# A graph kernel's opening: batch 0 gathers 15 rows and picks ten neighbours by rank, one maximum moves to layer 1, and the plain copy of the features goes

## The chip, the cores and the metric

One Trainium2 chip, one of its cores. The metric is the device time of one launch in microseconds (us), the median of several runs. A core has five engines with a queue each: PE (TensorE, matrix products), DVE (VectorE), ACT (ScalarE), POOL (GpSimd) and SP (SyncE, which issues most DMAs). They wait for each other through semaphores.

## The reference

For each of 8 graphs, x is 1024 x 128 (float32) and adj 1024 x 1024 (int32, symmetric, about 1.6% ones, the diagonal set). Four layers follow each other, each added to x:

```python
h = maximum(layernorm(x), 0)
# layer 0: maximum over the first S=25 neighbours (lowest index), then a linear map
idx  = the first 25 columns of each row of adj that are set
agg  = h[idx].max(axis=2)          # also max with 0 where the degree is <= 25
x    = x + relu(concat([h, agg]) @ W0 + b0)
# layers 1, 2 (4 heads), 3: graph attention
h    = maximum(layernorm(x), 0);  wh = h @ W (+ b)
e    = leaky_relu(s1[:, None] + s2[None, :], 0.2), masked by adj
x    = x + softmax(e) @ wh         # layer 1 with elu around the product
```

The output is x after the four layers.

## The kernel before, in words

A batch is one graph; T = 8 tiles of 128 nodes. The program has an opening and then eight turns, one for each batch: the turns of batches 0 to 5 are a hardware loop, those of 6 and 7 stand behind it. The turn of batch b finishes layer 0 of b, runs layers 1 to 3 of b, and beside that prepares layer 0 of batch b + 1 (and starts b + 2). The opening does for batch 0, and partly 1, what the turns do for the next batch, and builds the tables of all eight batches.

**Layer 0's maximum.** For each node tile PE turns the mask (`turn_mask`, L1168 on), multiplies it with triangular matrices (`rank`, two tiles at a time, four rounds) so that ranks of neighbours come out, and ACT keeps them (`keep_rank`, L990). `mark_near` on DVE marks the first 25. The neighbours are then found in groups: four consecutive rows form a set of four, and a table in DRAM (`h0_table`) holds the maximum of h over each of the 16 subsets of each set. `make_codes` (PE) and `list_sets` (DVE, L515 to L538) give 24 table rows per node, of which POOL gathers FIRST = 23 with one indirect DMA for each (`gather`, L431 to L442); `take_maximum` (DVE, L547 to L565) reduces them, in 3 slots of `gathered`: a gather of tile t waits for `gather_free`, so for the maximum of tile t - 3. The first 23 neighbours lie in at most 23 sets. The other two neighbours, 24th and 25th, are selected by rank: `pick` (DVE, L588) makes a one-hot matrix from the ranks, `unit` (PE, L1207) multiplies it with h, which is split in three bfloat16 parts (`part_high`, `part_remainder`, `part_middle`, `part_last`), 24 matmuls of 512 columns each, and `fold` (DVE, L598) takes the maximum into aggT. There are NP = 2 neighbours x 2 halves = 4 units a batch. `join` adds the gathered part. With 23 gathered, a gather and 4 units cover 25 neighbours.

**Tables.** `table_stats` and `invert` (DVE) give mean and variance, `norm_sets` (ACT, L1123) writes the single rows of each set, `build_sets` (DVE, L567 to L585) the other subsets, and `store_table` (SP, L354 to L362) sends them to DRAM: two DMAs for the table and four for a second tensor, `h0_plain`, with the features alone. x_next (the three parts come from it) and h (for layer 0's linear map) are loaded from `h0_plain`. The statistics of all batches stand in `cols`.

**What sets the order.** Every engine's queue is in the order of its program text; nothing passes a waiting instruction. For the opening that order is written out by hand for each engine (SP L364 to L401, POOL L445 to L452, DVE L884 to L956, ACT L1139 to L1163, PE L1431 to L1487). In the turns it comes from small tables keyed by (layer, i), i being the node tile of the attention in progress (L99 to L107): MAXIMA says which tile's maximum of the next batch is taken ahead of pair i, LISTS the lists, RANKS, TURNS and CODES the rest. MAXIMA in the kernel before puts tile 1 of the next batch at (2, 0): layer 2, i = 0.

In the attention, ACT makes rough edge weights (L1025), DVE masks them (L668 to L682), PE multiplies (L1389 to L1402), ACT scales the halves (L1087), and DVE finishes two tiles of nodes at every odd i (L785 to L808), in layer 1 with the ELU (L799 to L827). After the pair i = 7 DVE computes the norm of the second half, ACT writes h from it (L966), and PE turns it and starts the next layer. The update of xc that closes layer 0 is L845, one for each half of the nodes.

## Time and profile before

| what | value |
|---|---|
| runs shown | 2307.21, 2311.41, 2311.01 us; median 2311.01 |
| profiled execution, its own time | 2302.79 us |
| its span in the profile | 2301.1 us |
| mean granted clock of TensorE | 0.786 |
| busy in the span | PE 1498.1, DVE 1588.8, ACT 1053.9, POOL 1584.8 us |
| DMA queues | software (gathers) 96.56 MB, hardware (SP) 75.84 MB |

How to read it: busy time does not add to the span, as engines wait for each other. Times in rows are microseconds from the start of the span; "x8" is a count of merged instructions, and in square brackets stands the idle time of the engine just before, with what ended it. L560 is line 560 of the kernel before. The granted clock is a share of TensorE's 2.4 GHz.

### The profile page before, as it was taken

What the parts mean: (1) busy time and instruction counts of PE and PEld (TensorE: products, weight loads), DVE (VectorE), ACT (ScalarE), POOL (GpSimd) and SP (SyncE); (2) the same over time, 40 slices, a digit from 0 to 9 for tenths busy, and PEclk for the clock granted to TensorE, in tenths of its full rate; (3) what the DMA queues carried; (4) which work ended last, traced back from release to release, by engine and by line L of the source; (5) the groups of instructions that cost most, each with busy time, mean ns of one, the idle gap of its engine ahead of it and who ended that gap; (6) DMA issues with size and microseconds to landing.
All of it is one profiled execution on the core that took longest, in us unless ns stands there. A gap on an engine that the chain in (4) does not pass through costs nothing.

```text
span 2301.1 us, 50800 instructions
## 1 busy us (share of the span) xinstructions
PE 1498.1 (65%) x19639; PEld 1195.9 (52%) x19669; DVE 1588.8 (69%) x4005; ACT 1053.9 (46%) x2129; POOL 1584.8 (69%) x1486
## 2 busy tenths in 40 slices
PE   1314566875768766875768766875768766873676
PEld 1212344764646644764646644754546644762565
DVE  5345468766787668766787668766787668764664
ACT  2321245544475245543475245543474345533463
POOL 3777777777787777777777777777777777772000
PEclk8556768977788768987789778987788778976787
DMA  5665342244322433234323442134312432231000
GB/s 179 188 203 158 78 95 68 45 78 86 87 49 60 89 95 68 42 79 89 86 48 61 88 96 67 42 79 90 86 47 60 86 94 51 44 63 24 1 3 10
DMA packets 104990, 175.96 MB, mean 76 GB/s; under 512 B 27283, under 2 KB 68885, under 8 KB 102677
## 3 DMA queue, kind: packets, MB, share of 16 engines
q0 software_dynamic: 47104, 96.56, 22.5%
q1 hardware_dynamic: 57620, 75.84, 10.0%
q8 instruction: 169, 2.77, 0.5%
q14 instruction: 97, 0.79, 0.1%
HBM read 147.13 MB, written 25.17 MB: 75 GB/s over the span
## 4 chain that ended last, share of the span: by engine, by line
PE 35%; DVE 31%; issue 13%; ACT 12%; POOL 5%; DMA 3%; SPq 1%; DVEq 0%; ACTq 0%; POOLq 0%
PE ps_acc L1389 10%; ACT edges L1025 5%; POOL gathered L438 5%; PE ps_s L1189 4%; DVE edges L668 3%; PE ps_acc L1335 3%; PE ps_acc L1397 3%; PE ps_x L1299 3%; DVE part L744 2%; DVE edges L680 2%; PE ps_s L1214 2%; DMA adj_in<-in_adj_dram 2%; PE ps_acc L1402 2%; ACT cols L1087 2%; DVE top L531 2%
## 5 line engine op out<-in xcount | busy, mean ns | idle before, releaser
L438 POOL DMA_INDIRECT gathered<-h_table,index x1472 | 1582.3, 1075 | 504.2 <-issue 446.2
L1389 PE MATMUL ps_acc<-part,edges 128*128 128x129 bf16 x6144 | 447.8, 237 | 188.9 <-DVE edges L671 188.9
L1389 PEld LDWEIGHTS ps_acc<-part,edges 128*128 128x128 bf16 x6144 | 406.7, 106 | 222.5 <-DVE edges L671 179.7
L1397 PE MATMUL ps_acc<-part,edges 128*128 128x66 bf16 x6144 | 311.7, 198 | 124.5 <-DVE edges L680 115.1
L1087 ACT ACTIVATE cols<-ps_acc,t_neg 128x33 f32<-128x33 f32 (+1 forms) x384 | 126.9, 337 | 560.4 <-PE ps_acc L1389 385.9
L1397 PEld LDWEIGHTS ps_acc<-part,edges 128*128 128x128 bf16 x6144 | 273.9, 101 | 143.8 <-DVE edges L680 85.4
L1402 PE MATMUL ps_acc<-npart,mask 128*128 128x66 bf16 x3072 | 274.1, 201 | 0.0
L1025 ACT ACTIVATE edges<-ps_x,s_steep 128x1024 bf16<-128x1024 f32 x224 | 235.8, 1118 | 54.5 <-PE ps_x L1299 40.7
L560 DVE TENSOR_TENSOR gathered<-gathered 128x1408 f32<-128x1408 f32 (+1 forms) x128 | 164.8, 1288 | 28.3 <-DMA gathered<-h_table,index 26.1
L966 ACT ACTIVATE h<-xc,shift,rstd 128x128 f32<-128x128 f32 x192 | 79.0, 483 | 225.6 <-DVE shift L481 225.1
L1402 PEld LDWEIGHTS ps_acc<-npart,mask 128*128 128x128 bf16 x3072 | 171.0, 101 | 0.0
L680 DVE TENSOR_TENSOR edges<-edges,mask 128x1024 bf16<-128x1024 bf16 x224 | 143.4, 687 | 32.3 <-ACT edges L1025 26.5
L1214 PE MATMUL ps_s<-edges,h_part 128*128 128x512 bf16 x553 | 141.0, 417 | 16.4 <-DVE edges L595 12.2
L1189 PE MATMUL ps_s<-near,minus_one 128*128 128x256 bf16 x700 | 116.5, 302 | 47.1 <-ACT ranks L998 47.1
L785 DVE TENSOR_TENSOR cols<-cols 128x258 f32<-128x258 f32 (+1 forms) x128 | 46.1, 360 | 144.0 <-ACT cols L1087 121.9
L1025 ACT ACTIVATE edges<-ps_s,s_steep 128x1024 bf16<-128x1024 f32 x128 | 137.7, 1208 | 0.0
L1227 PE MATMUL ps_x<-ident,h 128*128 128x128 f32 x256 | 66.7, 335 | 104.5 <-ACT h L966 101.3
L1087 ACT ACTIVATE cols<-ps_acc,t_pos 128x33 f32<-128x33 f32 (+1 forms) x384 | 126.5, 336 | 0.0
L983 ACT ACTIVATE near<-ps_mask 128x1024 bf16<-128x1024 bf16 x64 | 66.0, 1031 | 120.0 <-PE ps_mask L1177 114.0
L1189 PEld LDWEIGHTS ps_s<-near,minus_one 128*128 128x128 bf16 x700 | 74.0, 108 | 62.9 <-issue 49.1
L1214 PEld LDWEIGHTS ps_s<-edges,h_part 128*128 128x128 bf16 x576 | 59.2, 106 | 90.2 <-issue 38.1
L1227 PEld LDWEIGHTS ps_x<-ident,h 128*128 128x128 f32 x256 | 35.5, 151 | 132.5 <-ACT h L966 92.4
(155 smaller groups left out, 2582.5 us busy)
## 6 DMA issues: line engine op xcount, KB each, us to landing
adj_in<-in_adj_dram SPq DMA_DIRECT2D x64, 512.0 KB
gathered<-h_table,index POOLq DMA_INDIRECT x1472
h_table<-edges SPq DMA_DIRECT2D x16, 1024.0 KB, 6.4
edges<-in_x_dram SPq DMA_DIRECT2D x8, 512.0 KB, 7.7
h_plain<-edges SPq DMA_DIRECT2D x32, 128.0 KB, 7.2
x_next<-h_plain SPq DMA_DIRECT2D x8, 512.0 KB, 4.1
h<-h_plain SPq DMA_DIRECT2D x8, 512.0 KB, 4.3
x_next<-in_x_dram SPq DMA_DIRECT2D x8, 512.0 KB
```

The lines of the kernel that those rows point to most:

```text
L438: nc.gpsimd.indirect_dma_start(out=gathered[:, t % SLOTS, k * C:(k + 1) * C], out_offset=None, in_=rows, in_offset=bass.IndirectOffsetOnAx ...
L560: step(nc.vector.tensor_tensor(rows[:, 0:pairs, :], rows[:, 0:pairs, :], rows[:, left - pairs:left, :], ALU.max))
L680: ins = nc.vector.tensor_tensor(edges[:, g, t, :], edges[:, g, t, :], mask[:, t, :], ALU.min)
L966: nc.scalar.activation(dst[:, t, :], src[:, t, :], ACT.Relu, bias=shift[:, k, t:t + 1], scale=rstd[:, k, t:t + 1]).then_inc(h_ready, 1)
L1025: nc.scalar.activation(edges[:, g, t, :], s1_row(k).rearrange("p a n -> p (a n)"), ACT.Relu, bias=s2_steep[:, at:at + 1], scale=STEEP).the ...
L1087: ins = nc.scalar.activation(halves[:, i % 4, s, g * D1:(g + 1) * D1], acc[:, g, s, :], ACT.Copy, scale=e[:, at:at + 1])
L1189: ins = nc.tensor.matmul(dst[:, r % 2, j % 2 * 2 * P:(j % 2 + 1) * 2 * P].rearrange("p (t n) -> p t n", t=2), minus_one[:, 0:1].to_broadca ...
L1214: ins = nc.tensor.matmul(unit_out[u], h0_part[:, k, j, :], one_hots[half][:, u % 2, j, :], start=(j == k == 0), stop=(j == T - 1 and k == 2))
L1227: ins = nc.tensor.transpose(ps_x[:, half, t % 4 * P:(t % 4 + 1) * P], src[:, t, :], ident[:, :])
L1389: ins = nc.tensor.matmul(acc[:, side * D1:(side + 1) * D1], edges[:, 2 * side, j, t * P:(t + 1) * P], part[:, k, at:at + D1], start=(j == ...
L1397: nc.tensor.matmul(acc[:, g * 2 * D1:(g + 1) * 2 * D1], edges[:, g0 + g, j, t * P:(t + 1) * P], part[:, k, at:at + 2 * D1], start=(j == g ...
L1402: ins = nc.tensor.matmul(acc_v[:, :, 1, :], mask[:, j, t * P:(t + 1) * P], npart[:, k, at:at + HG * D1].rearrange("p (h d) -> p h d", h=HG ...
```

## The change

Five things change:

- Batch 0 gathers FIRST_0 = 15 rows instead of 23, and ten neighbours are selected by rank: 20 units instead of 4, in 2 banks of `ps_acc`, with one-hot matrices in `part` and `cols`, which are free in the opening; the statistics move from `cols` to `wh`. Batches 1 to 7 keep 23 and 4.
- The written order of the opening is new on every engine, so that units, folds and picks run among the lists, maxima and table builds. The statistics of batches 1 to 7 are taken one by one, and x is loaded batch by batch.
- MAXIMA: tile 1 of the next batch moves from (2, 0) to (1, 7).
- The copy `h0_plain` goes, with its four stores for each batch. x_next and h are loaded from the single rows in the table, four DMAs each, one for each position in a set.
- A memset of the unused rows of one slot, and counts of semaphores that fit the new numbers.

```diff
+FIRST_0 = 15
-    MAXIMA = {(1, 2): 0, (2, 0): 1, (2, 3): 2, (2, 7): 3, (2, 14): 4, (3, 1): 5, (3, 7): 6}
+    MAXIMA = {(1, 2): 0, (1, 7): 1, (2, 3): 2, (2, 7): 3, (2, 14): 4, (3, 1): 5, (3, 7): 6}
-    STORES = [QUAD] + [2 + QUAD] * (B - 1)
+    STORES = [0] + [2] * (B - 1)
-    plain = nc.dram_tensor("h0_plain", (B, N, C), F32).ap()
+    set_rows = table.rearrange("(b t q r) c -> b q t r c", t=T, q=P // QUAD, r=SETS)
@@ SP
+            def load_alone(dst, b, done):
+                for k in range(QUAD):
+                    sp.dma_start(dst[k::QUAD, :, :], set_rows[b, :, :, alone_row(k), :]).then_inc(done, 16)
...
-                for k in range(QUAD):
-                    sp.dma_start(plain_quads[b, :, :, k, :], sets[:, b % 2, :, alone_row(k), :])\
-                      .then_inc(table_stored[b], 16)
...
+            load_all(0)
+            load_adj(0, 0)
+            load_all(1)
             load_adj(0, 1)
+            load_all(2)
             load_adj(0, 2)
             store_table(0)
             load_adj(0, 3)
...
+            load_part(0)
+            load_all(3)
             load_adj(0, 4)
+            load_all(4)
             load_adj(0, 5)
+            for b in (5, 6, 7):
+                load_all(b)
+            load_adj(0, 6)
+            load_alone(h, 0, h0_loaded)
+            load_adj(0, 7)
+            load_x(0)
+            load_adj(1, 0)
             for b in (1, 2):
                 store_table(b)
+            load_adj(1, 1)
             for b in (3, 4, 5):
                 store_table(b)
+            load_adj(1, 2)
+            store_table(6)
+            load_adj(1, 3)
+            store_table(7)
+            load_adj(1, 4)
@@ POOL
-                for k in range(FIRST):
+                for k in range(FIRST_0 if b == 0 else FIRST):
@@ DVE
+            def fold_pick(u):
+                fold(0, u)
+                if u + 2 < NU_0:
+                    pick(0, u + 2)
...
+            stats_of(0)
             invert(meanvar_all[:, 0:1], rstd_all[:, 0:1], shift_all[:, 0:1])
+            stats_of(1)
             build_sets(0)
...
+            near_tiles(0, 0, 1)
+            list_sets(0, 0)
+            weights()
+            list_sets(0, 1)
+            part_remainder(0)
+            stats_of(2)
+            part_last(0)
+            near_tiles(0, 2, 3)
+            pick(0, 0)
+            list_sets(0, 2)
+            pick(0, 1)
+            list_sets(0, 3)
+            fold_pick(0)
+            stats_of(3)
+            fold_pick(1)
+            stats_of(4)
+            near_tiles(0, 4, 5)
+            fold_pick(2)
+            take_maximum(0, 0)
+            list_sets(0, 4)
+            fold_pick(3)
+            stats_of(5, 6)
+            fold_pick(4)
+            stats_of(7)
             invert(meanvar_all[:, 1:B], rstd_all[:, 1:B], shift_all[:, 1:B])
+            fold_pick(5)
+            take_maximum(0, 1)
+            list_sets(0, 5)
+            near_tiles(0, 6, 7)
+            fold_pick(6)
+            build_sets(1)
...
+            fold_pick(13)
+            take_maximum(0, 4)
+            fold_pick(14)
+            build_sets(6)
+            fold_pick(15)
+            next_rows()
+            near_tiles(1, 0, 1)
+            list_sets(1, 0)
+            fold_pick(16)
+            take_maximum(0, 5)
+            fold_pick(17)
+            build_sets(7)
+            for u in range(18, NU_0):
+                fold_pick(u)
+            for pair in (2, 3):
+                bring_forward(0, pair)
+            join(0, 0)
+            take_maximum(0, 6)
+            list_sets(1, 1)
@@ ACT
+            keep_ranks(0, 4)
+            norm_sets(1)
+            for t in (6, 7):
+                keep_mask(0, t)
+                cast_mask((t + 1) // T, (t + 1) % T)
+            norm_sets(2)
+            keep_ranks(0, 6)
+            norm_sets(3)
+            norm_sets(4)
             for half in range(2):
                 keep_turned(0, 0, half, hT)
+            norm_sets(5)
+            keep_mask(1, 0)
+            cast_mask(1, 1)
+            norm_sets(6)
+            keep_mask(1, 1)
+            cast_mask(1, 2)
             keep_ranks(1, 0)
+            norm_sets(7)
@@ PE
+            units_0(2)
+            make_codes(0, 4)
+            units_0(3)
+            make_codes(0, 5)
+            turn_mask(0, 6)
+            units_0(4)
+            turn_mask(0, 7)
+            units_0(5)
+            rank_pair(0, 6, ps_s)
+            make_codes(0, 6)
+            units_0(6, 7, 8)
+            units_0(9)
+            make_codes(0, 7)
+            units_0(10, 11)
             turn_early(0, 0)
             turn_early(0, 1)
+            units_0(12)
             turn_agg(0, 0)
             turn_mask(1, 0)
+            units_0(13)
             turn_mask(1, 1)
+            rank_pair(1, 0, ps_s)
+            units_0(14, 15)
+            make_codes(1, 0)
+            units_0(*range(16, NU_0))
             turn_mask(1, 2)
             pe.wait_ge(rank_kept, 2 * T + 4)
             sage_bias()
             sage_h(0)
             make_codes(1, 1)
```

## Rows read from the trace of the kernel before

**Rows 1.** The page: chain shares (part 4); a DMA's landing (part 6).

```profile
PE 35%; DVE 31%; issue 13%; ACT 12%; POOL 5%; DMA 3%; SPq 1%; DVEq 0%; ACTq 0%; POOLq 0%
...
x_next<-h_plain SPq DMA_DIRECT2D x8, 512.0 KB, 4.1
```

**Rows 2.** Windows: PE, PEld, DVE, ACT, POOL busy; clock; DMA; GB/s.

```profile
0.00:266.00 266.00, 84.94 (x515) 55.70 (x517) 131.15 (x345) 64.89 (x114) 179.32 (x186) 0.66 0.58 170
...
292.00:552.00 260.00, 184.59 (x2455) 148.40 (x2457) 191.57 (x476) 128.30 (x258) 202.08 (x188) 0.80 0.36 73
```

**Rows 3.** Window of POOL's gathers of batch 0, same columns.

```profile
36.00:281.00 245.00, 188.17 (x184) 0.60 0.55 154
```

**Rows 4.** Timeline of DVE, 280 to 300 us.

```profile
284.05 2.62 DVE L560 TENSOR_TENSOR gathered<-gathered 128x1408 f32<-128x1408 f32 x2 [13.24 <-DMA gathered<-h_table,index]
...
292.29 0.69 DVE L845 SCALAR_TENSOR_TENSOR xc<-ps_s,x_next 128x512 f32<-128x512 f32 x1 [2.17 <-PE ps_s L1246]
```

**Rows 5.** Timeline of PE, 205 to 235 us: units.

```profile
212.63 7.16 PE L1214 MATMUL ps_s<-edges,h_part 128*128 128x512 bf16 x23 [12.18 <-DVE edges L595]
...
219.63 5.34 PE L1214 MATMUL ps_acc<-edges,h_part 128*128 128x512 bf16 x24
```

**Rows 6.** Timeline of DVE, same stretch: fold, pick, maximum.

```profile
225.01 0.69 DVE L607 TENSOR_TENSOR aggT<-aggT,ps_acc 128x512 f32<-128x512 f32 x1 [3.12 <-PE ps_acc L1214]
...
225.61 1.22 DVE L595 TENSOR_SCALAR edges<-ranks 128x4096 bf16<-128x4096 f16 x1
...
226.75 2.61 DVE L560 TENSOR_TENSOR gathered<-gathered 128x1408 f32<-128x1408 f32 x2
...
229.39 1.47 DVE L564 TENSOR_REDUCE agg<-gathered 128x128 f32<-128x768 f32 x1
```

**Rows 7.** The chain by time (start, us, what): adjacency loads.

```profile
7.38 9.13 DMA adj_in<-in_adj_dram
...
17.62 3.62 DMA adj_in<-in_adj_dram
...
101.80 11.18 DMA adj_in<-in_adj_dram
```

**Rows 8.** Timeline of POOL: first, fourth and last of six waits.

```profile
406.63 1.27 POOL L438 DMA_INDIRECT gathered<-h_table,index  x1 [1.23 <-DVE agg L564]
...
1444.05 1.27 POOL L438 DMA_INDIRECT gathered<-h_table,index  x1 [7.02 <-DVE agg L564]
...
1959.62 1.26 POOL L438 DMA_INDIRECT gathered<-h_table,index  x1 [1.22 <-DVE agg L564]
```

**Rows 9.** Timeline of DVE: the last turn's wait for a gather.

```profile
2093.35 2.62 DVE L560 TENSOR_TENSOR gathered<-gathered 128x1408 f32<-128x1408 f32 x2 [10.95 <-DMA gathered<-h_table,index]
```

**Rows 10.** The chain in order of time, turn 1, layer 1 to 2.

```profile
617.52 0.44 DVE codes L525
...
621.03 0.44 DVE cols L785
...
628.35 1.26 ACT h L966 x3
...
661.75 1.80 PE ps_x L1299 x4
```

**Rows 11.** Timeline of DVE: its next idle time in layer 2.

```profile
671.67 0.69 DVE L680 TENSOR_TENSOR edges<-edges,mask 128x1024 bf16<-128x1024 bf16 x1 [2.32 <-issue]
```

**Rows 12.** Windows of PE ahead of layers 2 and 3.

```profile
629.00:637.00 8.00, 7.29 (x31) 1.00 0.30 54
...
724.00:733.00 9.00, 8.61 (x25) 0.62 0.47 111
```

**Rows 13.** Timeline of SP, ACT: copy stores, x_next's load, use.

```profile
29.78 4.97 SPq L361 DMA_DIRECT2D h_plain<-edges  x4
...
553.02 0.40 SPq L323 DMA_DIRECT2D x_next<-h_plain  x1
...
559.71 1.05 ACT L1007 ACTIVATE h_part<-x_next 128x1024 bf16<-128x1024 f32 x1
```

More of the change, by code:

```diff
@@ L240, in graph_layers @@
         weights_ready = sem("weights_ready")
-        all_loaded = [sem("first_loaded"), sem("others_loaded")]
+        all_loaded = [sem(f"all_loaded{b}") for b in range(B)]
         x_loaded = sem("x_loaded")
@@ L315, in load_adj @@
                 sp.dma_start(adj_in[:, :], adj_v[b, t]).then_inc(adj_loaded, 16)
-            def table_rows(b):
-                return plain[b].rearrange("(t p) c -> p t c", p=P)
+            def load_alone(dst, b, done):
+                for k in range(QUAD):
+                    sp.dma_start(dst[k::QUAD, :, :], set_rows[b, :, :, alone_row(k), :]).then_inc(done, 16)
             def load_part(b):
-                first = isinstance(b, int) and b == 0
-                sp.wait_ge(table_stored[0 if first else B - 1], STORES[0 if first else B - 1] * 16)
-                sp.dma_start(x_next[:, :, :], table_rows(b)).then_inc(part_loaded, 16)
+                if is_first(b):
+                    for half in range(2):
+                        sp.wait_ge(rows_stored[half], 16)
+                else:
+                    sp.wait_ge(table_stored[B - 1], STORES[B - 1] * 16)
+                load_alone(x_next, b, part_loaded)
             def load_x(b):
@@ L612, in join @@
                 at = slice(half * 512, (half + 1) * 512)
-                dve.wait_ge(unit_used, b * NU + (half + 1) * NP)
+                n = NP_0 if is_first(b) else NP
+                dve.wait_ge(unit_used, units(b, (half + 1) * n))
                 dve.wait_ge(agg_ps, 2 * b + half + 1)
@@ new lines, in _ @@
+            build_sets(2)
+            fold_pick(8)
+            take_maximum(0, 2)
+            list_sets(0, 6)
+            fold_pick(9)
+            build_sets(3)
+            for pair in (0, 1):
+                bring_forward(0, pair)
+            fold_pick(10)
+            take_maximum(0, 3)
+            list_sets(0, 7)
+            fold_pick(11)
+            build_sets(4)
+            fold_pick(12)
+            build_sets(5)
+            fold_pick(13)
+            take_maximum(0, 4)
+            fold_pick(14)
@@ L935, in _ @@
                 dve.wait_ge(table_stored[b], STORES[b] * 16)
-            pick(0, 0)
-            pick(0, 1)
-            for u in range(NU):
-                fold(0, u)
-                if u + 2 < NU:
-                    pick(0, u + 2)
-                if u == 1:
-                    take_maximum(0, 4)
-            for pair in range(T // 2):
-                bring_forward(0, pair)
-            join(0, 0)
-            take_maximum(0, 5)
-            next_rows()
-            for t in range(2):
-                mark_near(1, t)
@@ L1429, in turn, with prepare_weights, rank_pair, units_0 @@
                     make_codes(*at)
+            def prepare_weights():
+                pe.wait_ge(weights_in, 16 * (11 + 2 * HM))
+                for n, l in enumerate((1, 3)):
+                    nc.tensor.transpose(ps_x[:, n, 0:C], wr[l][:, 0:C], ident[:, :]).then_inc(wprep_ps, 1)
+                    pe.wait_ge(wprep_sb, n + 1)
+                    nc.tensor.matmul(ps_wa[n][:, 0:2], w_turned[n], aggT[:, 2 * l:2 * l + 2],
+                                     start=True, stop=True).then_inc(wprep_ps, 1)
+                block_diag = aggT[:, 16:16 + 2 * HM]
+                nc.tensor.matmul(ps_wa[2][:, 0:2 * HM], hT[:, 0:C], block_diag, start=True, stop=True)
+                nc.tensor.matmul(ps_wa[2][0:1, 64:64 + 2 * HM], b2_col[:, 0:1], block_diag, start=True, stop=True)
+                pe.wait_ge(wprep_sb, 1)
+                nc.tensor.transpose(ps_x[:, 0, 0:C], hT[:, 0:C], ident[:, :]).then_inc(wprep_ps, 1)
+                pe.wait_ge(wprep_sb, 3)
+                nc.tensor.matmul(ps_x[:, 1, 0:C + 3 * HM], one[0:1, 0:1].to_broadcast([1, P]), b2_row[:, :], start=True, stop=True)\
+                  .then_inc(wprep_ps, 1)
+            def rank_pair(b, t, src):
+                for r in range(4):
+                    rank(b, t, r, src)
+            def units_0(*us):
+                for u in us:
+                    unit(0, u)
             pe.wait_ge(diag_ready, 3)
@@ L1457, in _ @@
-            for t in range(2, T, 2):
-                turn_mask(0, t)
-                turn_mask(0, t + 1)
-                for r in range(4):
-                    rank(0, t, r, ps_s)
-                make_codes(0, t)
-                make_codes(0, t + 1)
-            pe.wait_ge(weights_ready, 3)
+            turn_mask(0, 2)
+            turn_mask(0, 3)
+            pe.wait_ge(weights_ready, 3)
+            rank_pair(0, 2, ps_s)
+            make_codes(0, 2)
+            turn_mask(0, 4)
+            units_0(0)
```

229 lines of the change are left out of this document (102 added, 127 removed).

## The prediction

> **What bounds the kernel now.** I read the page, then windows, waits and the timeline. The chain that ended last [rows 1] spreads over PE, DVE and ACT: no engine is the bound, a chain of hand-overs is. The windows [rows 2] give three stretches: an opening that computes the aggregates of batch 0 and the tables of all batches, with DVE at 131 and PE at 85 of 266 us, then eight turns, of which one (292 to 552) is 260 us long with DVE at 192 and PE at 185, and a tail. In the opening POOL is the steady engine: its 184 gathers take 36 to 281 us, 245/184 = 1.33 us each [rows 3]. In turn 0 the second update of xc, which closes layer 0, stands at 292.29; on the way to it DVE waited 13.24 us for the last gathered tile [rows 4]. So the opening ends on gathers, and so does the last turn (a wait of 10.95 us [rows 9]). In between POOL waits for DVE once in most turns, at tile 4 of the next batch, six times between 406.63 and 1959.62, 1.2 to 7.0 us each [rows 8]: that is the wait for the second maximum. It costs nothing inside the turns, because the next turn does not wait for the tile it delays, except at the end.
>
> The change has three parts that pull differently: the opening, the place of one maximum in seven turns, and the copy.
>
> **The opening.** Gathers go from 184 to 120: 120 x 1.33 = 159 us instead of 245. In exchange batch 0 has 20 one-hot units instead of 4. One unit is 24 matmuls of 512 columns: 5.34 us at the full clock, 7.16 for 23 of them where PE had stood idle [rows 5]. Sixteen more are 85 us at the better rate. DVE pays 1.22 for a pick and 0.69 for a fold [rows 6]: 16 x 1.91 = 31 us. A maximum over 23 rows is 2.61 + 1.47 = 4.1 us [rows 6]; over 15 rows it handles 1408 instead of 2176 elements in the pairs and 512 instead of 768 in the reduction, so 1.7 + 1.0 = 2.7, seven times 1.4 less: -10. DVE therefore goes from 131 to about 152 us, PE from 85 to 170, both below 266; neither sum decides, the order does, so I walked it.
>
> The steps, with the durations of the rows: the adjacency tile 1 no longer stands behind seven x loads (9.13 us; 3.62 for a tile alone [rows 7]), so the first index comes near 31 us instead of 36.8. The weight step follows and ends near 36; ranks of the second pair and the three parts of h0 are there at 55. Units 0 to 4, interleaved with lists 2 to 4 (3.5 us each, as from the codes at 617.52 to the pair at 621.03 [rows 10]), run to 96. Then comes a stall that is written into the order: PE turns mask 7 ahead of unit 5; that needs ACT's keep_mask(0, 6), which stands behind norm_sets(1), which needs DVE's inversion for batches 1 to 7, after the last statistics, at about 104. After it ACT writes eight tiles, keeps the mask and casts the next (an estimate of 5 us), PE turns mask 7 at 110, and unit 5, which starts after a long idle time, takes 7.2: it ends near 118 and not 102. From 118 to 178 DVE has eight folds and eight picks (15), three maxima (8), three lists and the marks (12), five table builds and two mask passes. A build handles 2816 elements, at the 1.2 ns of the maximum's pair passes (2.61 us for 2176 [rows 6]) 3.4 us, so 17 for five. That is 52, with some 8 for hand-overs to PE 60. A gather waits for its slot there: tile 4 for the maximum of tile 1 at 123, tile 5 for 148, tile 6 for 164, tile 7 for 183 to 190; with 15 x 1.33 = 20 us each the last tile is in by 215. A second stall: the rank rounds of pair (1, 0) on ACT stand behind cast_mask(1, 2), whose load SP issues only behind store_table(5); such a load took 11.18 us behind a store [rows 7]. Table 5 is built near 180, so the load lands near 191, and four rank rounds follow. That puts units 14 to 19, six times 5.3 with a fold and a pick of DVE or another task between most of them, at 197 to 235; bias, features and the list (1, 1) stand behind them, the first update of xc near 250 and the second some 15 us later, with no wait for a gather: 265 against 292.29. **The opening gives 27 us.** The bounds: if every stall that I named vanished and PE stayed at the full clock, DVE's 152 us from 45 us on would put the second update at 220 (72 gained); if ten of the twenty units ran at half rate, 49 us would be added and the opening lose 22. I take the walk, since both stalls are in the program text; 8 us of it are for units that start after PE stood idle.
>
> **The second maximum** moves from layer 2, i = 0, to layer 1, i = 7, in the seven turns with a next batch. Where it stood it was hidden: in turn 1 it ran behind the edges that PE waited for; the chain went on through PE at 661.75 and not through DVE [rows 10], and DVE was idle for 2.32 us ahead of 671.67 [rows 11]. Removing it there gives 0; at most those 4.1 us, if ACT's next step waited for DVE, which no row shows. Where it goes, DVE is the chain: codes at 617.52, then the pair of i = 7 at 621.03 with no idle time ahead of it, the ELU, the norm, and ACT's h at 628.35 [rows 10]. Queued behind the new maximum are that pair, the ELU addition and the norm; ACT waits for the shift, PE for h. The chain itself goes through the list of 617.52 to the pair, so DVE is late there already and has no slack for another operation: 4.1 us in each of seven turns, **29 us lost**. The lower bound is 0 (none of it on the chain), the upper one is set by PE's clock, below.
>
> What it frees is POOL: tile 4 starts up to 7 us earlier, and POOL then waits for the next list instead. In the last turn the wait of 10.95 us should shrink to nearly nothing: the update then needs only what the norm, the maximum and the turn take. **11 us gained**, bounds 4 and 11.
>
> The granted clock is 1.00 between 629 and 637 us, where the unit in front keeps PE busy, and 0.62 between 724 and 733, where PE stood idle for 4 us before the same kind of step [rows 12]. With the maximum ahead, h comes at 632.4 while the unit still ends near 629, so PE stands idle for some 3 us before layer 2. I take no loss in the sum. By the Trainium skill, "TensorE: Matmul & The Clock Gate", Part 1, the throttled clock is the default and activity releases it; by that the gap speaks against the change, and the sum would go to that of the second rival.
>
> **The copy.** 32 stores of 128 KB and their SP issues go, all off the chain except in the opening's queue, where the walk has them; taken alone I give them 0 to 5 us inside the 27. Each load of x_next and h becomes four loads with every fourth partition. x_next is asked for at 553.02 and used by ACT at 559.71 [rows 13]; such a load landed 4.1 us after its issue [rows 1]. Three more issues at 0.40 each put the landing at 558.5, still ahead. Cost 0; if they take 1.24 us each, as the four stores of the copy did (4.97 us, same rows), the landing is at 560.8, 1 us late in each of seven turns, 7.
>
> **Sum.** -27 + 29 - 11 = -9. The profiled execution took 2302.79 us (span 2301.1), so it would become about 2294; the median of the runs shown is 2311.01, and the same 9 us off give 2302.
>
> **Rivals.** First, the opening stays bound by PE at the lower clock. For it: the granted clock there is 0.66 on average [rows 2]. Against it: consecutive units reach the full rate within the first of them [rows 5]. Then -27 turns into +22 and the total is 2311 + 22 + 29 - 11 = 2351. Second, the side slower than before: the maximum at layer 1, i = 7, costs more than itself, because PE idles ahead of layer 2 and runs its wh and s1 matmuls at half rate, 3 to 4 us more a turn. Price 4.1 + 3.5 = 7.6 x 7 = 53; with 27 and 11 gained, 2326. It decides as soon as PE's gap lowers the clock in front of layer 2. Third, the maximum is hidden after all: -27 - 11 = -38, 2273. Fourth, the walk is too pessimistic by 20 to 40 us, because tasks overlap that I put in a row: 2272. Fifth, the change does not free POOL and 11 us stay: then 2313, no change.
>
> **How the numbers follow.** A difference below about 0.2%, 4.6 us, can't be told from none. The forecast 0.35; PE at low clock in the opening 0.05; the dear maximum 0.17; hidden maximum 0.10; shorter opening 0.18; gains and losses that cancel, the fifth case among them, 0.15. The forecast case itself spreads over 2290 to 2313: 0.27 of it is faster, 0.07 within, 0.01 slower; of the cancelling case 0.11 is within and 0.04 slower. Faster 0.27 + 0.10 + 0.18 = 0.55; within 0.2% 0.07 + 0.11 = 0.18; slower 0.01 + 0.05 + 0.17 + 0.04 = 0.27. The range, 2266 to 2327, takes in the hidden maximum, the shorter opening and the dear maximum, and leaves out the first rival and the far ends.
>
> **What would show it.** In the profile after: first gather near 31 us and 120 of them for batch 0; first update of xc near 250 and the second 15 us later with no wait for a gather; a gap on PE between units 4 and 5 of some 13 us ahead of turn_mask; turns of 263 to 264 us instead of 259, with the pair of i = 7 directly behind the reduction of the second maximum; no POOL wait at tile 4; the last turn's wait for the gather gone. I am wrong if the turns keep 259 us, if they reach 267 and more with a granted clock below 1.00 in front of layer 2, or if the second update of xc lies outside 245 to 285.

## The result, and the profile of the kernel after

The changed kernel takes 2301.47 us (median of seven runs, 2293.55 to 2306.93) against 2311.01 for the kernel before in the same comparison (2306.74 to 2312.08): a ratio of 0.9963, 95% interval 0.9949 to 0.9977. It is faster by 5 to 12 us. The two profiled executions don't show that difference: 2302.73 after (span 2301.0) and 2302.79 before (span 2301.1). The execution profiled before stood 8 below its median, the one after 1 above. So the profiles say where time moved, and the medians how much is left.

The line that closes the opening and each turn is the second update of xc. The kernel before has it at 292.29 [rows 4] and, by the same line, 2101.58 in turn 7. DVE's timeline of the kernel after, of the opening's end and of the last turn (start, duration, what, idle time before it and what ended that):

```profile
240.41 0.69 DVE L884 SCALAR_TENSOR_TENSOR xc<-ps_s,x_next 128x512 f32<-128x512 f32 x1 [0.31 <-issue]
...
256.05 0.69 DVE L884 SCALAR_TENSOR_TENSOR xc<-ps_s,x_next 128x512 f32<-128x512 f32 x1 [1.25 <-PE ps_s L1344]
...
2091.61 2.62 DVE L596 TENSOR_TENSOR gathered<-gathered 128x1408 f32<-128x1408 f32 x2
...
2099.84 0.69 DVE L884 SCALAR_TENSOR_TENSOR xc<-ps_s,x_next 128x512 f32<-128x512 f32 x1 [2.17 <-PE ps_s L1344]
```

The last maximum has no bracket: the wait of 10.95 us for the gather [rows 9] is gone. From the sixteen rows of that line in each profile come the periods:

| stretch, us | before | after | difference | in the prediction |
|---|---|---|---|---|
| start to the second update of turn 0 | 292.29 | 256.05 | -36.2 | -27 |
| to that of turn 6 (six turns) | 1553.0 | 1594.1 | +41.0 | +24.6 |
| to that of turn 7 | 256.3 | 249.7 | -6.5 | -6.9 (4.1 less 11) |
| to the end | 199.5 | 201.2 | +1.6 | 0 |
| sum | 2301.1 | 2301.0 | -0.1 | -9 |

Turns 0 to 4 take 266.1 to 266.4 us, against 258.6 to 260.4 before; turn 5 takes 262.9 against 255.4. The page of the kernel after (chain shares; the queue of the gathers: packets, MB, share), then two of its windows (columns as in [rows 2]):

```profile
PE 37%; DVE 30%; issue 13%; ACT 11%; POOL 6%; DMA 2%; SPq 1%; DVEq 0%; ACTq 0%; POOLq 0%
...
q0 software_dynamic: 45056, 92.36, 19.1%
```

```profile
0.00:230.00 230.00, 159.13 (x819) 83.14 (x833) 142.51 (x361) 61.63 (x110) 136.44 (x134) 0.82 0.46 158
256.00:522.40 266.40, 188.43 (x2454) 150.55 (x2457) 192.59 (x476) 128.91 (x258) 203.02 (x190) 0.81 0.33 72
```

The chain is as mixed as before [rows 1], with 2 points more on PE; the queue moves 92.36 MB where it had 96.56, the 64 gathers less. In the opening PE has 159 us of work where it had 85, at a clock of 0.82 on average and not 0.66. A turn has the same work as in [rows 2], PE 4 us more and DVE 1, in 6.4 us more time.

**The opening.** It follows the walk of the prediction, and both stalls stand at their places; a part of the second has another cause. Timelines of POOL (first gather), PE (the two stalls), ACT and DVE:

```profile
28.83 1.10 POOL L476 DMA_INDIRECT gathered<-h_table,index  x1 [24.92 <-issue]
```

```profile
89.17 7.03 PE L1312 MATMUL ps_acc<-part,h_part 128*128 128x512 bf16 x24
108.75 1.04 PE L1273 MATMUL ps_mask<-ident_bf,adj_bf 128*128 128x128 bf16 x8 [12.55 <-ACT adj_bf L1055]
...
184.50 0.40 PE L1285 MATMUL ps_s<-near,before 128*128 128x256 bf16 x1 [6.50 <-ACT near L1063]
...
190.18 1.01 PE L1285 MATMUL ps_s<-near,minus_one 128*128 128x256 bf16 x4 [3.36 <-ACT ranks L1080]
```

```profile
103.65 3.19 ACT L1215 ACTIVATE edges<-edges,wh 128x128 f32<-128x128 f32 x8 [27.97 <-DVE wh L519]
106.74 1.00 ACT L1063 ACTIVATE near<-ps_mask 128x1024 bf16<-128x1024 bf16 x1
...
180.36 3.18 ACT L1215 ACTIVATE edges<-edges,wh 128x128 f32<-128x128 f32 x8 [5.97 <-DMA h_table<-edges]
...
188.49 1.06 ACT L1055 ACTIVATE adj_bf<-adj_in 128x1024 bf16<-128x1024 int32 x1 [4.04 <-DMA adj_in<-in_adj_dram]
```

```profile
200.84 0.69 DVE L645 TENSOR_TENSOR aggT<-aggT,ps_acc 128x512 f32<-128x512 f32 x1 [17.43 <-PE ps_acc L1312]
```

PE stands idle for 12.55 us ahead of the turn of mask 7. That turn needs ACT's mask of tile 6 and its cast of tile 7 (adj_bf), and both stand behind ACT's tiles of batch 1, which waited 27.97 us for DVE's inversion. The second stall, ahead of units 14 to 19, has two parts on PE, 6.50 and 3.36 us; DVE stands idle for 17.43 us there. The second part is the one that the prediction names: ACT's rank rounds stand behind a cast that waits 4.04 us for its adjacency tile. The first and longer part is another: ACT's mask of tile (1, 1) stands behind `norm_sets(6)`, which waits 5.97 us until an earlier table has been stored. Units 14 to 19 start at 195.7 and the last ends at 231. The first update follows 9 us later.

**The end of layer 1** in turn 1, timeline of DVE, then of PE, then three windows (PE, PEld, DVE, ACT, POOL busy, clock, DMA share, GB/s):

```profile
592.62 2.61 DVE L596 TENSOR_TENSOR gathered<-gathered 128x1408 f32<-128x1408 f32 x2
595.26 1.46 DVE L600 TENSOR_REDUCE agg<-gathered 128x128 f32<-128x768 f32 x1
596.63 0.42 DVE L824 TENSOR_TENSOR cols<-cols 128x258 f32<-128x258 f32 x1
...
614.70 0.28 DVE L739 TENSOR_REDUCE top_row<-ps_small 4x1 f32<-4x128 f32 x1 [2.23 <-PE ps_small L1441]
```

```profile
604.20 1.63 PE L1325 MATMUL ps_x<-ident,h 128*128 128x128 f32 x4 [3.28 <-ACT h L1046]
605.62 4.84 PE L1433 MATMUL ps_acc<-wr,hT 128*128 128x140 f32 x16
```

```profile
599.50:603.50 4.00, 1.42 (x7) 0.45 (x5) 3.45 (x20) 0.49 (x2) 3.08 (x4) 1.00 0.20 55
603.50:612.50 9.00, 8.19 (x24) 5.68 (x25) 6.90 (x16) 4.47 (x13) 7.17 (x7) 0.62 0.18 50
605.50:611.50 6.00, 6.00 (x19) 4.70 (x20) 4.09 (x8) 2.83 (x9) 4.78 (x5) 0.50 0.20 53
```

The pair of i = 7 stands directly behind the maximum, with no idle time: DVE is the chain, as the prediction had it. What it had not is the second part. PE has been idle for 3.28 us when the features of layer 2 come, and the next 9 us run at a mean clock of 0.62, where the kernel before had 1.00 [rows 12]; for six of them it is 0.50, the lower of the clock's two levels (1.2 GHz). Counted from the turn's second update, the pair comes 5.3 us later than before (74.2 against 68.9; 1.3 of it is older, from the start of layer 1, the other 4.0 are the maximum), and layer 2's `top_row` (a short step of DVE behind PE's first products of layer 2) 7.5 later (92.25 against 84.78). The clock's part is not the same in every turn. From the start of PE's features to `top_row` it takes 10.4 to 10.7 us in five of the seven turns, and 9.2 in turns 2 and 6, where the clock behind the gap is 0.81. The window of turn 2:

```profile
869.50:878.50 9.00, 8.05 (x27) 5.22 (x28) 6.92 (x16) 5.02 (x14) 6.99 (x7) 0.81 0.17 49
```

### The profile page after: what moved, and what is told of

The parts are those of the page before. It is cut to its first block, busy times and chain, and to the rows that moved or that the text cites. A ratio compares the mean times of both kernels' runs of the same rounds, so it can differ in the third digit from the quotient of the medians.

```text
span 2301.0 us, 51683 instructions
## 1 busy us (share of the span) xinstructions
PE 1601.7 (70%) x20012; PEld 1239.5 (54%) x20053; DVE 1614.5 (70%) x4038; ACT 1059.4 (46%) x2129; POOL 1513.5 (66%) x1422
## 3 DMA queue, kind: packets, MB, share of 16 engines
q0 software_dynamic: 45056, 92.36, 19.1%
## 4 chain that ended last, share of the span: by engine, by line
PE 37%; DVE 30%; issue 13%; ACT 11%; POOL 6%; DMA 2%; SPq 1%; DVEq 0%; ACTq 0%; POOLq 0%
PE ps_acc L1487 11%; POOL gathered L476 6%; ACT edges L1107 5%; PE ps_acc L1433 4%; PE ps_s L1285 4%; PE ps_acc L1312 4%; DVE edges L707 3%; PE ps_acc L1495 3%; PE ps_x L1397 3%; DVE part L783 2%; DVE gathered L596 2%; DVE edges L719 2%; ACT cols L1169 2%; PE ps_acc L1500 2%; PE ps_acc L1285 1%
## 5 line engine op out<-in xcount | busy, mean ns | idle before, releaser
L476 POOL DMA_INDIRECT gathered<-h_table,index x1408 | 1511.0, 1073 | 572.5 <-issue 448.5
L1325 PE MATMUL ps_x<-ident,h 128*128 128x128 f32 x256 | 73.5, 352 | 128.3 <-ACT h L1046 124.4
L596 DVE TENSOR_TENSOR gathered<-gathered 128x768 f32<-128x768 f32 (+3 forms) x128 | 159.2, 1244 | 2.2
L1312 PE MATMUL ps_s<-edges,h_part 128*128 128x512 bf16 x483 | 123.6, 418 | 4.3 <-issue 3.6
L1433 PE MATMUL ps_acc<-wr,hT 128*128 128x131 f32 (+1 forms) x384 | 112.6, 457 | 10.2 <-ACT wh L1128 9.6
L1433 PEld LDWEIGHTS ps_acc<-wr,hT 128*128 128x128 f32 x384 | 89.1, 311 | 28.7 <-ACT wh L1128 26.7
```

The lines of the kernel that those rows point to most:

```text
L476: nc.gpsimd.indirect_dma_start(out=gathered[:, t % SLOTS, k * C:(k + 1) * C], out_offset=None, in_=rows, in_offset=bass.IndirectOffsetOnAx ...
L596: step(nc.vector.tensor_tensor(rows[:, 0:pairs, :], rows[:, 0:pairs, :], rows[:, left - pairs:left, :], ALU.max))
L1312: ins = nc.tensor.matmul(unit_bank(b, u), h0_part[:, k, j, :], one_hot(b, half, u)[:, j, :], start=(j == k == 0), stop=(j == T - 1 and k = ...
L1325: ins = nc.tensor.transpose(ps_x[:, half, t % 4 * P:(t % 4 + 1) * P], src[:, t, :], ident[:, :])
L1433: nc.tensor.matmul(o, hT[:, t * P:(t + 1) * P], wr[layer][:, :], start=True, stop=True)\
```

## The experiments

Times are medians, each beside runs of the kernel before on the same chip (2309.81, 2311.56 and 2308.64 us in the three groups); the ratio is to those, with its 95% interval. To compare: the change as a whole is 0.9963. "Turns" are the periods between second updates in the profile.

### The maximum back where it was, in the changed kernel

```diff
-    MAXIMA = {(1, 2): 0, (1, 7): 1, (2, 3): 2, ...
+    MAXIMA = {(1, 2): 0, (2, 0): 1, (2, 3): 2, ...
```

> The changed kernel with the second maximum back at layer 2, i = 0. Theory: the maximum costs its own 4.1 us on the chain of each turn, and about 1.4 us more because PE then starts layer 2's matmuls after an idle time: turns of 266.2 become 260.7, seven times 5.5 = 38 gained, and the last turn's wait for the gather (11 us) comes back: 2301 - 38 + 11 = 2274, between 2270 and 2280. By the sum of the prediction (4.1 only): 2301 - 29 + 11 = 2283. Rival, the maximum is hidden at (1, 7) and the longer turns come from the four loads that replace the copy: turns stay at 266, total 2301 to 2312.

2267.74 us, ratio 0.9822 (0.9804 to 0.9840): 34 faster than the change, 6 below the number expected. Turns 0 to 4 take 258.7 to 262.1. The last turn (255.3) has the gather wait back. DVE's timeline there, and the windows of PE around the change of layers:

```profile
2055.33 2.62 DVE L596 TENSOR_TENSOR gathered<-gathered 128x1408 f32<-128x1408 f32 x2 [10.69 <-DMA gathered<-h_table,index]
```

```profile
588.60:592.60 4.00, 3.59 (x21) 2.37 (x19) 3.79 (x11) 2.81 (x10) 3.09 (x4) 1.00 0.22 59
592.60:601.60 9.00, 8.24 (x33) 3.97 (x33) 5.88 (x19) 5.68 (x11) 6.87 (x8) 1.00 0.18 47
```

PE is busy for 3.59 of the 4 us, and the stretch behind runs at 1.00. The opening and the copy alone are therefore worth 1.8%, 42 us, and the move of the maximum gives most of it away. The rival that the maximum is hidden falls, and with it the copy as the cause of the longer turns. The six turns still take 5.6 us more in all than before the change (1558.6 against 1553.0), 0.9 a turn; what that is stays open.

### The maximum alone, in the kernel before

```diff
-    MAXIMA = {(1, 2): 0, (2, 0): 1, (2, 3): 2, ...
+    MAXIMA = {(1, 2): 0, (1, 7): 1, (2, 3): 2, ...
```

> The kernel before with nothing changed but the place of the second maximum, (2, 0) to (1, 7). Theory: turns of 259.6 become about 265.1, seven times 5.5 = 38 lost, the last gather wait (10.95 us) goes: 2311 + 38 - 11 = 2338, between 2333 and 2343. By the 4.1 us of the prediction alone 2329. Rival, hidden maximum: 2300 to 2311. The waits of POOL for DVE at tile 4 are gone by every theory but the fifth rival.

2335.41 us, ratio 1.0108 (1.0091 to 1.0125): 26 slower. Turns 0 to 4 take 265.4 to 266.3, as after the whole change, and the last one 249.6. The second window of PE behind layer 1:

```profile
640.10:649.10 9.00, 8.80 (x25) 5.84 (x26) 6.23 (x14) 4.09 (x14) 7.29 (x6) 0.62 0.15 44
```

With the 11 us that the last turn gains, a turn's price is (26 + 11) / 7 = 5.2 us here and (34 + 11) / 7 = 6.4 from the experiment above, and not 4.1. The six turns in the profiles give 6.6 and 5.9.

### PE kept busy up to layer 2

```diff
                             pe.wait_ge(rank_kept, 2 * (b + 1) * T + 12)
+                            pe.wait_ge(part_ready, b + 2)
+                            pe.wait_ge(one_hot_ready, units(b + 1, NP - 1))
+                            for _ in range(14):
+                                nc.tensor.matmul(unit_bank(b + 1, NP - 2), h0_part[:, 0, 0, :],
+                                                 one_hot(b + 1, 0, NP - 2)[:, 0, :], start=True, stop=True)
                             unit(b + 1, NP - 2)
```

> The changed kernel with 14 idle matmuls of 512 columns (results overwritten) ahead of the unit that precedes layer 2, in the seven turns with a next batch, so that PE is busy until the features of layer 2 come. DVE's fold of that unit is 6.5 us later than the unit's end, so it isn't delayed. Theory: of the 6.6 us by which a turn became longer, 4.1 are the maximum itself and 2.5 PE's matmuls at the low clock behind its idle 3.28 us; with PE busy the stretch runs at clock 1.00 and a turn takes 263.7 and not 266.2: seven times 2.5 = 17 gained, total 2284, between 2280 and 2290. Rival, the low clock is not what makes up the rest (another hand-over is): turns stay at 266.2 with the clock at 1.00, total 2301. Rival, the idle matmuls themselves delay layer 2: turns of 267 to 269, 2307 to 2320.

2291.84 us, ratio 0.9934 (0.9909 to 0.9959): 7 us less than the change by the ratios, 10 by the medians, 11 by the profiles; not the 17 expected. PE's timeline and window in turn 2:

```profile
856.94 5.34 PE L1312 MATMUL ps_s<-edges,h_part 128*128 128x512 bf16 x24
862.53 1.48 PE L1325 MATMUL ps_x<-ident,h 128*128 128x128 f32 x4 [0.25 <-ACT h L1046]
```

```profile
862.70:871.70 9.00, 7.66 (x31) 4.17 (x30) 6.60 (x16) 5.59 (x14) 7.17 (x7) 1.00 0.18 46
```

The idle 3.28 us became 0.25 and the clock is 1.00. In turn 1, whose layer 1 ends in step with that of the change within 0.1 us, top_row of layer 2 comes at 90.25 and not 92.25: 2.0 us is the price of the low clock there. From the start of the features to top_row the padded kernel takes 8.4 us in all seven turns, so the price is 2.0 to 2.2 us in five turns of the change and 0.8 in the two where its clock was 0.81. Turns 1 to 3 take 262.7 to 263.7, but turns 0 and 5 are as long as in the change, and turn 4 took 268.8. All seven periods together are 7.3 us shorter, 1 us a turn; the other 4.3 of the profile's 11 are in the opening, which the edit does not touch. The 95% intervals of the two ratios overlap. The kernel with the maximum at i = 6, further down, is the same program as the change and ran on the same chip as this one: it took 2303.96 us, 12 more, and its interval (0.9961 to 0.9990) lies just outside this one's. So work that nobody needs does make the kernel faster, by some 7 us, and the mechanism is shown; of the 2.0 us at its place about a half reaches the end of the turn.

### The maximum behind the norm, list 5 one place later

```diff
-    LISTS = {(1, 0): 3, (1, 6): 4, (2, -1): 5, ...
-    MAXIMA = {(1, 2): 0, (1, 7): 1, (2, 3): 2, ...
+    LISTS = {(1, 0): 3, (1, 6): 4, (2, 0): 5, ...
+    MAXIMA = {(1, 2): 0, (2, -1): 1, (2, 3): 2, ...
```

> The changed kernel with the maximum of tile 1 at the end of layer 1 (behind the norm, where DVE waits for PE anyway) and list 5, which stood there, moved to layer 2, i = 0. Theory: what costs is the place ahead of the pair i = 7, not how early the maximum is; behind the norm it is hidden, POOL is freed nearly as early. Turns of 266.2 become about 260.7 (seven times 5.5 = 38 gained) and the last gather wait stays away: 2263, between 2258 and 2272. Rival, DVE's work anywhere near the change of layers adds to the chain: turns stay at 264 to 266, total 2290 to 2301. Rival, list 5 comes too late and POOL starves: the last turn's gather wait returns with up to 11 us, total 2274.

2261.83 us, ratio 0.9810 (0.9787 to 0.9833): 40 faster than the change. Four turns take 259.3 to 259.8 (turn 4 takes 262.8), and the last (248.3) keeps its gain, though DVE waits 2.50 us for a gather in it. DVE's timeline in turn 1:

```profile
589.10 0.16 DVE L519 SCALAR_TENSOR_TENSOR shift<-meanvar,rstd 128x4 f32<-128x4 f32 x1
590.73 0.69 DVE L642 COPY aggT<-ps_s 128x512 f32<-128x512 f32 x1 [1.47 <-PE ps_s L1312]
...
592.49 2.60 DVE L596 TENSOR_TENSOR gathered<-gathered 128x1408 f32<-128x1408 f32 x2
595.12 1.46 DVE L600 TENSOR_REDUCE agg<-gathered 128x128 f32<-128x768 f32 x1
...
598.43 0.28 DVE L739 TENSOR_REDUCE top_row<-ps_small 4x1 f32<-4x128 f32 x1 [0.28 <-PE ps_small L1441]
```

The shift that ACT needs is out at 589.1, and the maximum runs while ACT and PE make layer 2's first products. It starts 9.5 us later in the turn than in the change (79.7 against 70.2), and POOL never waits for it.

### The maximum at i = 6 and at i = 5

```diff
+    MAXIMA = {(1, 2): 0, (1, 6): 1, (2, 3): 2, ...     first kernel
+    MAXIMA = {(1, 2): 0, (1, 5): 1, (2, 3): 2, ...     second kernel
```

> The changed kernel with the second maximum one place earlier, ahead of i = 6 of layer 1 and not of i = 7. Theory: DVE has no idle time of 1 us or more between 60.7 and 81 us of the turn (it did have 2.4 us ahead of the pair i = 5 and 3.7 ahead of i = 3), so at i = 6 it costs as much as at i = 7: turns of 266, total 2297 to 2304. Rival, only the place directly ahead of the last pair is dear, and one place earlier the delay is absorbed: turns of 260 to 262, total 2262 to 2274.

2303.96 us, ratio 0.9976 (0.9961 to 0.9990); turns 0 to 4 take 266.1 to 266.3 but for one of 269.7. It tells nothing of the theory: with no other work between list 4 and the pair, the order of every engine is that of the change. It is a repeat, and its 0.13% show how far two sets of runs of one program stand apart.

> The changed kernel with the second maximum ahead of the pair i = 5 of layer 1. Theory: DVE waits 2.4 us for ACT there, so 2.4 of the 4.1 us are hidden and the rest arrives at the end of the layer: PE's gap is short enough to keep the clock, turns of 261.5 to 264, total 2268 to 2290. Rival, as dear as at i = 7: turns 266, total 2301. Rival, the gathered tile 1 is not there yet at i = 5 and DVE waits for it: turns of 267 and more, with a wait for the gather in the trace ahead of the maximum.

2277.52 us, ratio 0.9865 (0.9844 to 0.9885); turns 0 to 4 take 262.7 to 263.0, 266.2 once. The place where DVE had waited for ACT takes a part of the maximum: the 2.38 us of idle time ahead of the pair are filled, the rest comes through as the theory says. PE's timeline behind layer 1 of turn 1:

```profile
590.45 6.45 PE L1312 MATMUL ps_s<-edges,h_part 128*128 128x512 bf16 x23 [0.43 <-issue]
596.89 1.48 PE L1325 MATMUL ps_x<-ident,h 128*128 128x128 f32 x4
```

The unit now ends as the features come, with no gap, and the window behind shows the clock at 1.00:

```profile
598.70:607.70 9.00, 7.71 (x32) 4.15 (x32) 6.12 (x17) 4.90 (x14) 7.00 (x7) 1.00 0.19 51
```

A half of the price is saved, the clock's part with it.

### The copy back

```diff
-    STORES = [0] + [2] * (B - 1)
+    STORES = [QUAD] + [2 + QUAD] * (B - 1)
...
-                for k in range(QUAD):
-                    sp.dma_start(dst[k::QUAD, :, :], set_rows[b, :, :, alone_row(k), :]).then_inc(done, 16)
+                sp.dma_start(dst[:, :, :], plain[b].rearrange("(t p) c -> p t c", p=P)).then_inc(done, 16)
...
+                for k in range(QUAD):
+                    sp.dma_start(plain_quads[b, :, :, k, :], sets[:, b % 2, :, alone_row(k), :])\
+                      .then_inc(table_stored[b], 16)
```

> The changed kernel with the plain copy of the features, its four stores a batch and the single loads back. Theory: ACT's wait of 1.2 us for x_next in layer 1 goes, turns of 266.2 become 265.0, seven times 1.2 = 8 gained; in the opening 32 more store issues on SP delay adjacency tiles and cost 0 to 8: 2293 to 2301 in all, turns at 265. Rival, the copy costs nothing in the turns either way: turns stay at 266.2 and the total is 2301 to 2309. Rival, the copy's removal is what shortened the opening: the second update of xc moves from 256 to 265 or more and the total to 2305 or more.

2305.62 us over twelve runs, ratio 0.9983 (0.9970 to 0.9995). Turns 1 to 4 take 266.1 to 266.4, turn 0 takes 264.9: my theory of 1.2 us a turn falls, and the rival that the copy makes no difference in the turns holds. The second update of turn 0 is at 261.4 against 256.05 (249.7 to 257.1 in the seven kernels with the change's opening), so the removal may be worth up to 5 us in the opening; the total (4 us, intervals that overlap) is at the edge of what can be told.

### ACT's first part later in layer 1

```diff
-                if more and layer == 1:
-                    part_high(b + 1)
                 for t in range(T):
                     act.wait_ge(wh_ps, b * 24 + 8 * (layer - 1) + t + 1)
                     nc.scalar.activation(wh[:, t, 0:C + 3 * H], ps_w[t % 2][:, 0:C + 3 * H], ACT.Copy)\
                       .then_inc(wh_sb, 1)
+                if more and layer == 1:
+                    part_high(b + 1)
```

> The changed kernel with ACT's first part of the next batch's features behind the copies of wh in layer 1, not ahead of them. Theory: its wait of 1.17 us for the four loads of x_next and the copy itself are then off the chain: 1.2 to 2 us a turn, seven times, so turns of 264.3 to 265 and a total of 2287 to 2293. Rival, the wait is hidden behind another one: turns stay at 266.2, total 2301.

2299.05 us, ratio 0.9950 (0.9935 to 0.9965): nothing that can be told from the change, and the theory falls. ACT's wait is there all the same. SP's issue and ACT's timeline in the kernel after:

```profile
523.36 3.18 SPq L347 DMA_DIRECT2D x_next<-h_table  x4
```

```profile
531.24 1.06 ACT L1089 ACTIVATE h_part<-x_next 128x1024 bf16<-128x1024 f32 x1 [1.17 <-DMA x_next<-h_table]
```

The four issues take 0.80 us each, and ACT waits 1.17 us, which it did not before [rows 13]. With the part later, layer 2's top_row comes 2.2 us earlier in turn 1, and the lead is still 2.7 us at 207 us of the turn. Then it goes. Windows of PE ahead of the next first update, the change first, then this kernel:

```profile
742.50:762.50 20.00, 20.00 (x292) 19.46 (x290) 10.69 (x26) 6.07 (x14) 7.42 (x8) 1.00 0.33 68
```

```profile
743.50:763.50 20.00, 20.00 (x263) 19.41 (x261) 11.86 (x26) 6.05 (x13) 6.38 (x7) 0.91 0.34 67
```

PE is busy all the time in both, but at a clock of 0.91 and not 1.00, and from list 8 to list 9 this kernel takes 11.3 us where the change takes 9.7. That is 1.6 us of the lead; the other 1.3 had gone just before, where DVE waits 2.13 us for ACT and 0.88 in the change. The turn is 266.3 again. One other turn kept the lead (262.7).

### Twenty units and 23 gathers

```diff
-                for k in range(FIRST_0 if b == 0 else FIRST):
+                for k in range(FIRST):
...
-                left = FIRST_0 if is_first(b) else FIRST
+                left = FIRST
```

The counts in `fetched` follow. 

> The changed kernel in which batch 0 gathers 23 rows again and its maxima take 23, with all twenty units and the new order kept, so that rows 16 to 23 are work done twice. Theory: the opening became shorter because of the 64 gathers less; with them back POOL is the bound from 29 us on, 184 times 1.33 = 245 and its waits of 20 to 39 us for DVE: the second update of xc comes at 290 to 315 and not at 256, total 2335 to 2360. Rival, it is the new order that shortened the opening (earlier first index, loads and stores spread out), POOL has room: second update at 256 to 270, total 2301 to 2315.

2349.19 us, ratio 1.0166 (1.0147 to 1.0184): 48 slower than the change. DVE's timeline:

```profile
289.91 2.62 DVE L596 TENSOR_TENSOR gathered<-gathered 128x1408 f32<-128x1408 f32 x2 [16.73 <-DMA gathered<-h_table,index]
...
298.14 0.69 DVE L884 SCALAR_TENSOR_TENSOR xc<-ps_s,x_next 128x512 f32<-128x512 f32 x1 [2.17 <-PE ps_s L1344]
```

With the new order and all its units, the second update stands at 298.14 behind four waits of DVE for gathers, 52 us in all. So it is the 64 gathers less that shorten the opening. The new order with its twenty units, but without fewer gathers, does not; the new order with only four units was not run.

### ACT's order in the opening

First kernel: `norm_sets(1)` behind the masks of tiles 6 and 7. Second kernel: the second edit as well.

```diff
             keep_ranks(0, 4)
-            norm_sets(1)
             for t in (6, 7):
                 keep_mask(0, t)
                 cast_mask((t + 1) // T, (t + 1) % T)
+            norm_sets(1)
             norm_sets(2)
...
-            norm_sets(5)
             keep_mask(1, 0)
             cast_mask(1, 1)
-            norm_sets(6)
+            norm_sets(5)
             keep_mask(1, 1)
-            cast_mask(1, 2)
             keep_ranks(1, 0)
+            cast_mask(1, 2)
+            norm_sets(6)
             norm_sets(7)
```

> The changed kernel with ACT's norm_sets(1) behind the masks of tiles 6 and 7 in the opening. Theory: PE's idle 12.55 us ahead of turn_mask for tile 7 is there because keep_mask(0, 6) stands behind norm_sets(1) in ACT's queue; without that the stall goes, unit 5 ends some 12 us earlier, and the second update of xc moves from 256 to 243 to 248: total 2288 to 2293. Rival, DVE's inversion or the table builds bound the stretch: the update stays at 253 to 256, total 2298 to 2301.

2287.09 us, ratio 0.9904 (0.9887 to 0.9922): 14 faster than the change. PE's timeline:

```profile
95.80 0.61 PE L1273 MATMUL ps_mask<-ident_bf,adj_bf 128*128 128x128 bf16 x8
96.25 5.34 PE L1312 MATMUL ps_acc<-cols,h_part 128*128 128x512 bf16 x24
```

Unit 5 runs at 96 and not at 110, at the full rate, and the second update comes at 239.79, 16 us earlier. The stall was on the path with all of its length: its 12.55 us and 1.4 for the slower unit behind it make the 14 of the medians.

> As the kernel with norm_sets(1) moved, and besides the rank rounds of pair (1, 0) on ACT ahead of the cast that waits for adjacency tile (1, 2). Theory: the second stall (PE 6.50 us, DVE 17.43 us) shrinks as well, the second update of xc comes 3 to 10 us earlier still, at 235 to 243: total 2280 to 2288. Rival, both stalls hide behind one bound (DVE's own work): the two kernels are within 2 us of each other.

2286.13 us, ratio 0.9896 (0.9879 to 0.9913), second update at 235.70. The edit takes ACT's mask and rank rounds out from behind both of its waits, that for the table's store and that for the adjacency tile. PE's timeline, at the place where 6.50 us stood:

```profile
167.48 0.28 PE L1285 MATMUL ps_s<-near,before 128*128 128x256 bf16 x1 [1.12 <-ACT near L1063]
```

The second part of the stall (3.36 us) is gone. The opening is 4 us shorter in the profile; the medians differ by 1, and the intervals overlap, so its worth in the total stays open.

### All of it together

The swap, the late part and both edits in the opening.

> The changed kernel with all four edits: maximum of tile 1 behind layer 1's norm and list 5 at layer 2, i = 0; the late first part; both moves in the opening. Theory: the gains add, since they lie on different stretches: 38 + 10 + 10 + 6 = 64 off 2301, so 2237, between 2228 and 2252. Rival, the earlier opening is eaten by a wait in the first turn, and the turns go back to a bound of 260: 2250 to 2265.

2233.92 us, ratio 0.9683 (0.9663 to 0.9704): 3.2% below the kernel before and 68 us below the change. Turns 0 to 4 take 257.0 to 259.0, and a turn's window shows the work of one of before [rows 2] in less time, at a clock of 0.82:

```profile
235.50:494.30 258.80, 185.54 (x2457) 148.23 (x2457) 192.09 (x477) 128.57 (x258) 201.29 (x189) 0.82 0.35 74
```

The single gains, 40, 2 and 15 us, make 57 (by the ratios 35, 3 and 15, so 54, against 65 together); why together they give some 11 more was not taken apart.

## Why the prediction was right, and where it was not

The total was forecast at 2302 and is 2301.5, well within its range, and faster was the likeliest side. The number owes much to luck. The opening gave 9 us more than its term, the six turns took 16 more than theirs and the end 2, a net 9 against the forecast. The profiled execution on which the sum was made stood 8 below the median that the sum was set on, and that took them back.

- **The opening, -27.** The mechanism was right: batch 0 is no longer bound by its gathers, and both stalls stand where the walk put them (unit 5 behind a turn of mask at 108.75, predicted 110; units 14 to 19 from 195.7, predicted 197). For the second one that is partly luck: the cause that the walk names gives 3.36 us of it, and 6.50 come from ACT's wait for a table's store, which the walk did not have. The size was short by 9 us: 4 us in the last six units, which ended at 231 and not 235, and 6 in the step from their end to the first update (9 us, where the walk took 15). In seven kernels with the opening of the change the second update came at 249.7 to 257.1, so the term is -35 to -43.
- **The second maximum, +4.1 a turn.** This step failed, by its second sentence: "I take no loss in the sum" for PE's clock. The maximum lies on the chain as said, with 4.0 of its 4.1 us. But PE's gap, forecast at some 3 us, was 3.28, and the next stretch ran at 0.62. The two moves of the maximum put the whole price at 5.2 to 6.4 us a turn by the medians (5.9 and 6.6 in the profiles), where the sum had 4.1. The low clock costs 2.0 to 2.2 us of that at the place itself in five turns and 0.8 in two. The second rival had this mechanism and its place right and priced it at 7.6; its total of 2326 did not come, because the opening gave 9 us more and the price was smaller. That a busy PE holds the clock agrees with the Trainium skill, "TensorE: Matmul & The Clock Gate", Part 1, by which the throttled clock is the default and activity releases it; the padded kernel shows it here with 1.00 against 0.62.
- **What would show it wrong** named turns of 267 and more with a low clock in front of layer 2. The clock is there and the turns take 266.2. The sign to go by was the clock and not the last 0.8 us.
- **The last gather wait, -11.** Right: the last period is 6.5 us shorter with the maximum's own price in it, and the wait is back (10.69 us) as soon as the maximum is where it was.
- **POOL freed.** Right at the point named: none of the waits at tile 4 is left. POOL now waits for the maximum of tile 2 in five turns (1.2 to 5.0 us) and for that of tile 6 at the end of a turn (6.1 us once, then 12.4). No step of DVE waits for a gather in the whole trace, so these waits delay nothing there.
- **The copy, 0, bounded by 1 us a turn.** The four issues take 0.80 us each, between the prediction's 0.40 and 1.24, and ACT does wait 1.2 us at the place named, near the bound. The kernels with the copy back and with the late part show that it mostly does not reach the end of a turn. (With 0.40 us an issue the prediction's own terms give 558.3, not 558.5; nothing hangs on it.)
- **Profile and median.** The sum of -9 was made against the profiled execution and set on the median. By the two profiles it is -0.1, by the medians -9.5. In the three groups of experiments the kernel before stood at 2308.6 to 2311.6 while its profiled execution had 2302.8. The forecast of 2294 for a profiled execution missed by 9.

## What to carry to other kernels

Ask of a moved operation not only what it costs on its own engine but how long the next engine then stands idle, and read the granted clock behind that gap: here 4.1 us of DVE work became 5.2 to 6.4. The place next to the chain decides, not the amount of work: a few instructions later, behind the value that the others wait for, the same maximum was hidden, and POOL did not wait for it there either. When a hand-written order shows a stall that one queue's order explains, undo it first; one moved line gave 14 us here, more than the whole change.

## What the runs showed that I had not expected

Fourteen useless matmuls in front of layer 2 made the kernel some 7 us faster in its turns. Turns 0 to 4 of the change and of many of its variants fall near 259.4, 262.8, 266.2 and 269.7 us, some 3.4 apart, though not all do (260.8 with the maximum back, 264.9 with the copy back, 257.0 with everything together): a lead of 2.7 us carried to the last quarter of a turn came to nothing in one turn and to 3.5 in another. Gains smaller than such a step can't be read from one turn; why the lengths come in steps was not tried.
